# Gate logits of a fused attention, scan and expert kernel as eight more columns of the second attention's output product, in another order of steps

## The chip, the cores and the metric

One core of a Trainium2 chip (NeuronCore). The time is the device time of one execution in microseconds. The kernel before took 1658.18 us as the median of 3 runs (1657.03 to 1659.58).

## The reference

The input x is 64 sequences of 64 tokens with 256 channels, float32. Four parts follow one another, each row (token) independent except inside its own sequence:

- stream a: layer norm, 16-head attention with one key and value head, a bias table, a causal and a padding mask, output product (1024 to 256), layer norm with a gain;
- stream b: a gated state-space block (RMS norm, products in, a decay and a linear recurrence over 64 positions, gate, product out), added to x;
- stream c, first part: a second attention with normalised queries and keys and a bias that a small network computes from the distance of two positions; then `ln(out @ Wout, g_out)`, where `ln` subtracts the mean over 256 channels, divides by the standard deviation and multiplies by the gain;
- stream c, second part (experts): `logits = xt @ gate_w + gate_b` for 8 experts, the largest one is chosen, and the row becomes its expert's product `xt @ expert_w[e] + expert_b[e]`, added to the running x.

The change concerns the last layer norm and the logits: `xt = (o - mean(o)) * rstd * g_out` with `o = OT @ Wout`.

## The kernel before, in words

A tile is 128 rows, two whole sequences; there are 32 tiles. Each stream (a, b, c) is cut into named steps, and each step is a small function for one engine: c.W is the output product on TensorE, c.st2 its statistics on VectorE, c.rstd2 the reciprocal root on ScalarE, c.c the normalised rows on VectorE, c.ct their transposes on TensorE, c.cT and c.cl the copy in a high and a low float32r part, c.ex0 to c.ex3 the experts' products two at a time, c.lg the gate's product and its softmax preparation, c.le, c.oh and c.oT the choice of an expert, c.ac0 to c.ac7 the sums over experts, c.out and c.store the end. Stream b's E0 to E3 are products whose results ScalarE exponentiates (two outputs for E2 and E3, three for E0 and E1), u0 to u3 are GpSimd's products with them, b.m0 and b.m1 TensorE's products of u0, u1 and u2, u3, t0 to t3 VectorE's, y0 to y3 GpSimd's sums, and b.y its gate.

`ORDER` (line 107) is a list of steps per engine, written out by hand or a planner. `c.W@4` means: in iteration i the engine does step W of stream c for tile i - 4. Every engine runs its own list for iterations 0 to 36 in order, so the steps of several tiles interleave; engines meet through semaphores, one per stream and engine, whose values `Progress.at` works out from the order. `TURNS` (line 141) gives for each of the 8 PSUM banks which unit uses it in which turn, and which step frees it (`c.W@4>dve.cn`: VectorE's cn frees the bank). A unit waits in `banks.free` for the step that frees its predecessor. The hooks `before={...}` put the setup ahead of iteration 0, of iteration 2 (TensorE, ScalarE, VectorE) and of iteration 3 (GpSimd's folding of C's bias; SP's expert loads).

In iteration order TensorE's list begins at a.PT0, and c.W, b.z, a.xt, c.ct, b.yT, b.xiT, c.lg, c.ex0, b.out, b.a0, b.a1 follow one another near its end. The product `product` (line 631) runs three float32r passes (high x high, low weights x high, high weights x low) for each of two halves of the 256 channels, so that the gate's product for 8 experts is six instructions of 8 columns (lines 863 to 869). The output product c.W (line 738) is plain float32: 8 products of 256 columns, which the trace shows as 16 matmul passes. In the trace `c_c` and `acc` are the two buffers of the experts' sums, `c_c` being first the normalised row.

Lines that the steps touch: c.W 744, c.ct 860, the gate's product 634 to 636 with `gate_w`, c.rstd2 1016, c.lg on VectorE 1430 to 1438, c.cl 1427, gate parts in the setup 1599 and 1613, C's folding 1710 and 1714, E's exponentials 1111 and 1116, u 1688, y 1696 and the gate b.y 1702.

Of the kernel before, what the change touches and what calls it, by code (L numbers as in the profile page):

```python
# [1765 lines left out]
```

## Time and profile before

| | |
|---|---|
| median of 3 runs | 1658.18 us (1657.03 to 1659.58) |
| the profiled execution's own time | 1662.17 us |
| its span (first to last instruction) | 1660.3 us |
| mean granted TensorE clock | 0.963 of full |
| busy: TensorE matmul, weight load | 1483.6 us (89%), 1172.8 us (71%) |
| busy: VectorE, ScalarE, GpSimd | 1142.1 (69%), 1028.1 (62%), 860.0 us (52%) |
| DMA | 28.24 MB, 17 GB/s on average |

The page of the profile gives busy time by engine, the span in 40 slices, the chain that ended last and the costliest groups of instructions; the trace behind it answers for every instruction when it started, how long it took and what its engine waited for. An order of time lists one engine's instructions with their start from the beginning of the span; where a row ends in brackets, the engine was idle that long before it, and the arrow names what released it. Matmuls are pipelined: their modelled duration overlaps the next one's, so that differences of starts say more than durations.

### The profile page before, as it was taken

How to read it: one execution, taken by the hardware profiler on the slowest of the kernel's cores; microseconds unless marked ns; L12 is line 12 of the kernel's file. 1: busy time of each engine (PE TensorE's matmuls, PEld its weight loads, DVE VectorE, ACT ScalarE, POOL GpSimd, SP SyncE). 2: the span in 40 equal slices, each digit the busy share in tenths (PEclk: the TensorE clock that was granted, in tenths of full speed). 3: DMA queues.
4: the chain of work that ended last, by engine and by line, in shares of the span. 5: the costliest groups of instructions: out<-in, count | busy, mean ns of one | idle time of the engine just before them, and what ended most of it. 6: DMA issues, size and time to landing. Idle time of an engine off the chain costs nothing.

```text
span 1660.3 us, 37684 instructions
## 1 busy us (share of the span) xinstructions
PE 1483.6 (89%) x13903; PEld 1172.8 (71%) x13903; DVE 1142.1 (69%) x2622; ACT 1028.1 (62%) x2431; POOL 860.0 (52%) x552
## 2 busy tenths in 40 slices
PE   2277899999999999999999999999999999998865
PEld 2165777777877777777877777777877777776653
DVE  4635777777777777777777777777777777775533
ACT  1355666666666666666666666666666666666521
POOL 1025555655555555655555555655555555654421
PEclk9588999999999999999999999999999999999977
...
DMA packets 40378, 28.24 MB, mean 17 GB/s; under 512 B 19826, under 2 KB 38402, under 8 KB 40196
## 3 DMA queue, kind: packets, MB, share of 16 engines
...
q14 instruction: 69, 0.57, 0.1%
...
## 4 chain that ended last, share of the span: by engine, by line
DVE 35%; PE 24%; issue 15%; POOL 13%; ACT 8%; DVEq 1%; POOLq 0%; ACTq 0%
PE bank L744 7%; POOL c_prob L1648 4%; POOL c_prob L1657 4%; PE bank L734 2%; DVE a_xn L1228 2%; DVE a_prob L1297 2%; PE bank L721 2%; DVE c_c L1462 2%; DVE a_sum L1303 2%; PE bank L709 2%; DVE c_mx L1285 2%; DVE c_sum L1303 2%; PE bank L634 2%; ACT c_prob L995 2%; ACT Ef L1116 2%
## 5 line engine op out<-in xcount | busy, mean ns | idle before, releaser
L1663 POOL TENSOR_TENSOR a_prob<-a_prob,a_rden 128x1024 f32<-128x1024 f32 x32 | 62.8, 1963 | 330.3 <-DVE a_rden L1308 330.3
L1696 POOL TENSOR_TENSOR y<-y,u 128x512 f32<-128x512 f32 x128 | 165.7, 1295 | 21.8 <-DVE u L1402 11.0
L1116 ACT ACTIVATE Ef<-bank 64x512 f32<-64x512 f32 x256 | 150.6, 588 | 4.7
L1688 POOL TENSOR_TENSOR u<-xe,Ef 128x512 f32<-128x512 f32 x96 | 132.7, 1396 | 38.0 <-ACT Ef L1116 38.0
L1643 POOL TENSOR_TENSOR c_prob<-c_qT 128x1024 f32<-128x1024 f32 x32 | 60.6, 1893 | 162.5 <-ACT c_qT L970 162.5
L680 PE MATMUL bank<-a_xnT,a_wq 128*128 128x128 f32 x1024 | 129.7, 281 | 0.3 <-DVE c_prob L1278 0.3
L680 PEld LDWEIGHTS bank<-a_xnT,a_wq 128*128 128x128 f32 x1024 | 123.5, 194 | 6.0 <-DVE c_prob L1278 0.5
L1285 DVE TENSOR_REDUCE c_mx<-c_prob 128x16 f32<-128x1024 f32 x32 | 39.0, 1220 | 126.7 <-POOL c_prob L1657 126.7
L744 PE MATMUL bank<-c_wo,c_prob 128*128 128x256 f32 x512 | 119.7, 387 | 4.4 <-ACT c_prob L1010 4.4
L680 PE MATMUL bank<-c_xnT,c_wq 128*128 128x128 f32 x1024 | 122.8, 278 | 0.0
L1657 POOL TENSOR_TENSOR a_prob<-a_prob,a_mask 128x1024 f32<-128x1024 f32 x32 | 75.9, 2371 | 83.7 <-DVE a_prob L1274 83.7
L680 PEld LDWEIGHTS bank<-c_xnT,c_wq 128*128 128x128 f32 x1024 | 116.7, 192 | 2.2
L744 PE MATMUL bank<-a_wo,a_prob 128*128 128x256 f32 x512 | 115.8, 379 | 1.4 <-ACT a_prob L1010 1.4
L744 PEld LDWEIGHTS bank<-c_wo,c_prob 128*128 128x128 f32 x512 | 95.8, 192 | 27.2 <-DVE u L1406 12.6
L634 PE MATMUL bank<-w_e_hi,cT_hi 128*128 128x512 f32 x256 | 113.9, 445 | 0.0
L1648 POOL TENSOR_TENSOR c_prob<-c_prob,c_bias 128x1024 f32<-128x1024 f32 x32 | 76.0, 2374 | 71.7 <-DVE c_prob L1278 71.7
L744 PEld LDWEIGHTS bank<-a_wo,a_prob 128*128 128x128 f32 x512 | 96.8, 190 | 16.2 <-ACT a_prob L1010 2.2
L635 PE MATMUL bank<-w_e_lo,cT_hi 128*128 128x512 f32 x256 | 103.4, 404 | 0.0
L636 PE MATMUL bank<-w_e_hi,cT_lo 128*128 128x512 f32 x256 | 103.3, 403 | 0.0
L1010 ACT ACTIVATE c_prob<-bank,nv_col 64x512 f32<-64x512 f32 x128 | 83.9, 680 | 27.4 <-PE bank L734 25.8
L1406 DVE TENSOR_TENSOR u<-bank,Ef 64x512 f32<-64x512 f32 x128 | 88.1, 688 | 11.1 <-PE bank L829 7.3
L1010 ACT ACTIVATE a_prob<-bank,nv_col 64x512 f32<-64x512 f32 x128 | 83.9, 680 | 5.3 <-PE bank L734 2.9
...
## 6 DMA issues: line engine op xcount, KB each, us to landing
...
```

Of the source, the lines that this page charges most:

```text
L634: pe.matmul(out, lhs[0][:, k, :], rhs[0], start=first, stop=False)
L635: pe.matmul(out, lhs[0][:, k, :], rhs[1], start=False, stop=False)
L636: return pe.matmul(out, lhs[1][:, k, :], rhs[0], start=False, stop=last)
L680: mm = pe.matmul(bank(f"q{half}")[:, m * P:(m + 1) * P], X.wq[:, k, hp * P:(hp + 1) * P], X.xnT[:, k, :], start=k == 0, stop=k == KD - 1)
L744: mm = pe.matmul(bank("W")[:, 0:D], X.OT[:, hp, :], X.wo[:, hp, :], start=hp == 0, stop=hp == HP - 1)
L1010: act.activation(X.OT[part, :, b * S:(b + 1) * S], banks[f"{s}.O{half}"][part, :].rearrange("p (h i) -> p h i", h=HP), ACT.Identity, bias= ...
L1116: act.activation(Ef[l][seq, :], src, ACT.Exp, scale=-1.0).then_inc(a.done(f"E{l}{b}"), 1)
L1406: dve.tensor_tensor(tm[l][seq, :], bank[other, :], Ef[l][seq, :], ALU.mult)\
L1648: pool.tensor_tensor(X.prob[:, :, :], X.prob[:, :, :], X.bias[:, :, :], ALU.add)\
L1657: pool.tensor_tensor(X.prob[:, :, :], X.prob[:, :, :], X.mask[:, :].unsqueeze(1).broadcast_to([P, H, S]), ALU.add)\
L1688: pool.tensor_tensor(u[l][:, :], xi[:, :], (E0u if l == 0 else Ef[l])[:, :], ALU.mult)\
L1696: pool.tensor_tensor(y[:, :], y[:, :], tm[l][:, :], ALU.add).then_inc(g.done(f"y{l}"), 1)
```

## The change

The gate's product leaves TensorE's list. In the setup the gate weights are multiplied with g_out, their mean over the 256 channels is subtracted (so that subtracting the row's mean afterwards is not needed), and Wout times these centred weights, a 1024 x 8 matrix, is put beside Wout as columns 256 to 263. c.W then gives the unnormalised logits in the same pass, and VectorE multiplies them by rstd2 and adds gate_b in one operation that reads c.W's bank. For this the setup transposes Wout (16 transposes in 4 rounds, which ScalarE copies out), and multiplies (16 small products); TensorE, ScalarE and VectorE each wait for it at the end of their setup.

The order is new on all engines. The iteration is cut at another place (TensorE's list begins at b.a1 instead of a.PT0), GpSimd's lags are one higher, and within the cycle steps are moved. The bank of c.W is freed by VectorE's lb instead of cn, and c.ct takes its turn in that same bank.

```diff
 ORDER = {
     "pe": """
-        a.PT0@2 a.PT1@2 b.gt@3 c.S@4 c.qs@4 b.E0@3 b.E2@3 c.qt@4 a.O@2 a.kv@1 a.q0@1 b.E1@3 b.E3@3 c.oT@5
-        c.ex2@5 a.W@2 a.q1@1 c.ex3@5 b.G@3 a.S@1 c.PT0@4 c.PT1@4 b.m0@3 b.xt@2 c.O@4 b.m1@3 c.eb@5 b.x@2
-        c.W@4 b.z@2 a.xt@0 c.ct@4 b.yT@3 b.xiT@2 c.lg@4 c.ex0@4 b.out@3 b.a0@2 b.a1@2 c.xt@3 c.ex1@4 c.kv@3
-        c.q0@3 c.q1@3 c.kT@3""",
+        b.a1@3 c.xt@4 c.ex1@5 c.kv@4 c.q0@4 c.q1@4 a.PT0@2 c.kT@4 a.PT1@2 c.oT@5 b.gt@3 c.S@4 c.qs@4 c.qt@4
+        a.kv@1 a.O@2 b.E0@3 c.ex2@5 b.E1@3 b.E2@3 b.E3@3 a.q0@1 a.W@2 b.G@3 a.q1@1 b.m0@3 c.ex3@5 c.PT0@4
+        c.PT1@4 a.S@1 b.xt@2 c.O@4 b.m1@3 c.eb@5 b.x@2 c.W@4 b.z@2 b.yT@3 b.xiT@2 a.xt@0 c.ct@4 b.out@3
+        c.ex0@4 b.a0@2""",
     "act": """
-        c.O0@5 c.O1@5 b.xe@3 b.xs@3 c.rstd2@5 c.cT@5 b.ze@3 b.yT@4 a.xnT@1 b.xiT@3 a.expm@2 c.le@5 a.prob@2
-        b.zs@3 a.rstd@0 c.rstd@4 b.ae0@3 b.ae1@3 c.xnT@4 b.nl@3 c.ksq@4 c.kr@4 c.q0@4 c.q1@4 a.PT0@2 a.PT1@2
-        b.BT@3 c.qr@4 b.E0@3 a.O0@2 a.O1@2 b.E1@3 b.E2@3 c.expm@4 b.E3@3 c.prob@4 a.rstd2@2 c.oT@5 a.q0@1
-        a.q1@1 b.rms@2 c.PT0@4 c.PT1@4 b.xnT@2""",
+        b.ae0@3 c.xnT@4 b.zs@3 b.ae1@3 c.ksq@4 c.kr@4 c.q0@4 c.q1@4 a.PT0@2 a.PT1@2 b.nl@3 c.oT@5 c.qr@4
+        b.BT@3 a.O0@2 a.O1@2 b.E2@3 b.E3@3 b.E0@3 b.E1@3 c.expm@4 c.prob@4 a.rstd@0 a.q0@1 a.rstd2@2 a.q1@1
+        b.rms@2 c.PT0@4 c.PT1@4 b.xnT@2 c.O0@4 c.O1@4 b.xe@2 b.xs@2 c.rstd2@4 a.expm@1 b.yT@3 b.ze@2 c.cT@4
+        b.xiT@2 a.prob@1 c.le@4 c.rstd@3 a.xnT@0""",
     "dve": """
-        b.xi@3 c.c@5 c.cl@5 b.zg@3 a.sub@2 c.lg@5 b.xl@3 a.st@0 c.oh@5 c.ac0@5 b.x1@4 c.st@4 c.xn@4 a.den@2
-        b.ag@3 b.zi@3 a.xn@0 c.ac1@5 c.ac2@5 b.BC@3 c.ks@4 b.nh@3 a.mk@1 c.V@4 c.mk@4 c.ac3@5 c.K@4 c.qs@4
-        c.S0@4 c.S1@4 a.K@1 a.V@1 c.mx@4 c.sub@4 c.ac4@5 a.st2@2 c.den@4 c.ac5@5 c.ac6@5 a.c@2 c.ac7@5
-        b.Gm@3 b.xn@2 a.S0@1 a.S1@1 b.t1@3 b.yl@2 b.t0@3 b.t3@3 b.t2@3 c.out@5 b.xg@2 a.mx@1 c.st2@4""",
+        c.cl@5 b.xl@3 b.zg@3 c.oh@5 c.ac0@5 b.x1@4 c.st@4 c.xn@4 a.den@2 c.mk@4 c.ac1@5 c.ac2@5
+        b.BC@3 b.ag@3 b.zi@3 c.ac3@5 c.ks@4 c.K@4 a.st@0 c.V@4 c.qs@4 b.nh@3 c.S0@4 c.S1@4 a.K@1 a.V@1
+        a.mk@1 c.ac4@5 c.ac5@5 c.mx@4 c.sub@4 a.st2@2 b.Gm@3 c.den@4 a.c@2 b.t1@3 b.t0@3 b.xn@2 a.S0@1
+        a.S1@1 c.ac6@5 b.yl@2 b.t2@3 c.ac7@5 b.t3@3 b.xg@2 a.mx@1 c.out@5 c.st2@4 b.xi@2 a.xn@0 c.c@4 c.lg@4
+        a.sub@1""",
     "pool": """
-        b.y@3 a.norm@1 c.qsq@3 b.resid@2 b.dx@2 c.addb@3 c.addm@3 b.u0@2 b.u2@2 b.u1@2 c.norm@3 b.u3@2
-        a.addm@0 b.y0@2 b.y1@2 b.y2@2 b.y3@2""",
+        b.u1@4 b.u0@4 c.norm@5 b.u3@4 b.y0@4 b.y1@4 a.addm@2 b.y2@4 b.y3@4 b.y@4 a.norm@2 b.dx@3 c.qsq@4
+        b.resid@3 c.addb@4 c.addm@4 b.u2@3""",
     "sp": """
-        a.mask@1 b.xres@3 a.x@0 c.mask@3 c.store@5""",
+        a.mask@1 a.x@0 c.store@5 c.mask@2 b.xres@2""",
...
-        b.E0@3>act.E10 b.E3@3>act.E31 b.G@3>dve.Gm b.m0x@3>dve.t1 c.W@4>dve.cn c.ct@4>dve.cl c.ex0@4>dve.ac1""",
+        c.kT@4>dve.K1 c.S1@4>dve.S1 b.E2@3>act.E30 c.PT1@4>act.PT1 c.O1@4>act.O11 b.z@2>dve.zi""",
     7: """
-        b.gt@3>act.CD3 c.qt@4>act.qr_l b.E1@3>act.E11 c.ex3@5>dve.ac7 b.m0s@3>dve.t0 c.kv@3>dve.V""",
+        c.kv@4>dve.V b.E0@3>act.E10 c.ex3@5>dve.ac7 c.W@4>dve.lb c.ct@4>dve.cl""",
...
-            X.wo = sb(f"{s}_wo", [P, HP, D])
+            X.wo = sb(f"{s}_wo", [P, HP, D + (NE if s == "c" else 0)])
...
-                        mm = pe.matmul(bank("W")[:, 0:D], X.OT[:, hp, :], X.wo[:, hp, :],
+                        mm = pe.matmul(bank("W")[:, 0:X.wo.shape[2]], X.OT[:, hp, :], X.wo[:, hp, :],
                                        start=hp == 0, stop=hp == HP - 1)
...
-                def lg(t):
-                    pe.wait_ge(*banks.free("c.lg", t))
-                    pe.wait_ge(*dve.at("cl", t))
-                    for k in range(KD):
-                        mm = product(banks["c.lg"][:, 0:NE], cT, [w[:, k, :] for w in gate_w], k,
-                                     k == 0, k == KD - 1)
-                    mm.then_inc(p.done("lg"), 1)
...
+                        if n == 0:
+                            pe.wait_ge(*dve.at("cl", t))
...
+                pe.wait_ge(fold_dve, 1)
+                for k in range(KD):
+                    mm = pe.matmul(bank[0][:, 16:16 + NE], bias_ones[:, :].bitcast(F32), gate_w[:, k, :],
+                                   start=k == 0, stop=k == KD - 1)
+                mm.then_inc(fold_pe, 1)
...
+                pe.wait_ge(ld_c, n_ld[ld_c.name])
+                for r in range(4):
+                    if r >= 2:
+                        pe.wait_ge(fold_act, r - 1)
+                    for n in range(4):
+                        hp, k = 2 * r + n // 2, n % 2
+                        mm = pe.transpose(bank[1 + r % 2][:, n * P:(n + 1) * P], C.wo[:, hp, k * P:(k + 1) * P], ident)
+                    mm.then_inc(fold_pe, 1)
+                pe.wait_ge(fold_dve, 2)
+                pe.wait_ge(fold_act, 4)
+                for hp in range(HP):
+                    for k in range(KD):
+                        n = 2 * (hp % 2) + k
+                        mm = pe.matmul(bank[0][:, 64 + hp * NE:64 + (hp + 1) * NE], Ef[hp // 2][:, n * P:(n + 1) * P],
+                                       gate_w[:, k, :], start=k == 0, stop=k == KD - 1)
+                mm.then_inc(fold_pe, 1)
+                pe.wait_ge(fold_dve, 3)
...
+                for r in range(4):
+                    act.wait_ge(fold_pe, 2 + r)
+                    act.copy(Ef[r][:, :], mlp_bank[1 + r % 2][:, :]).then_inc(fold_act, 1)
+                act.wait_ge(fold_pe, 6)
...
-                    dve.wait_ge(*p.at("lg", t))
+                    dve.wait_ge(*act.at("rstd2", t))
                     dve.wait_ge(*d.at("oh", t - 1))
-                    dve.tensor_tensor(lb[:, :], banks["c.lg"][:, 0:NE], gate_b[:, :], ALU.add)\
-                       .then_inc(d.done("lb"), 1)
+                    dve.scalar_tensor_tensor(lb[:, :], banks["c.W"][:, D:D + NE], C.rstd2[:, :], gate_b[:, :],
+                                             ALU.mult, ALU.add).then_inc(d.done("lb"), 1)
...
+                dve.wait_ge(fold_pe, 6)
+                dve.tensor_copy(C.wo[:, :, D:], bank[0][:, 64:64 + HP * NE].rearrange("p (h n) -> p h n", h=HP))\
+                   .then_inc(fold_dve, 1)
```

## Rows read from the trace of the kernel before

**Rows 1.** Busy time of each engine over the steady stretch: us, then busy us and instructions by engine, granted clock, DMA share.

```profile
420.00:1400.00 980.00, 946.04 (x9108) 752.25 (x9107) 723.33 (x1657) 663.54 (x1573) 557.21 (x357) 1.00 0.04 10
```

**Rows 2.** TensorE in order of time, one period: start us, us, line, out<-in, count, idle before.

```profile
802.73 0.28 PE L634 MATMUL bank<-w_abc_hi,xiT_hi 128*128 128x272 f32 x1
...
812.79 1.16 PE L709 MATMUL bank<-c_K,c_qT 64*64 64x64 f32 x64
...
815.03 0.30 PE L698 MATMUL bank<-consts,qss 128*128 128x128 f32 x1
...
830.42 1.06 PE L721 MATMUL bank<-consts,c_prob 128*128 128x128 f32 x8 [0.51 <-POOL c_prob L1663]
...
836.85 3.69 PE L744 MATMUL bank<-c_wo,c_prob 128*128 128x256 f32 x16
840.19 0.58 PE L634 MATMUL bank<-w_in_hi,ynT_hi 128*128 128x512 f32 x1
...
842.52 0.41 PE L860 MATMUL bank<-consts,c_c 128*128 128x128 f32 x2 [0.38 <-DVE c_c L1324]
...
843.95 0.24 PE L634 MATMUL bank<-gate_w_hi,cT_hi 128*128 128x8 f32 x1
...
844.61 0.49 PE L634 MATMUL bank<-w_e_hi,cT_hi 128*128 128x512 f32 x1
...
849.46 0.29 PE L634 MATMUL bank<-w_abc_hi,xiT_hi 128*128 128x272 f32 x1
```

**Rows 3.** ScalarE in order of time, same period, same columns.

```profile
813.23 1.10 ACT L1097 COPY CD<-bank 32x128 f32<-32x128 f32 x4
815.37 0.18 ACT L977 ACTIVATE qr_l<-bank 128x16 f32<-128x16 f32 x1 [1.04 <-PE bank L698]
...
817.87 2.67 ACT L1010 ACTIVATE a_prob<-bank,nv_col 64x512 f32<-64x512 f32 x4
...
821.06 2.43 ACT L1116 ACTIVATE Ef<-bank 64x512 f32<-64x512 f32 x4
...
825.49 1.06 ACT L995 ACTIVATE c_prob<-c_prob 128x1024 f32<-128x1024 f32 x1
```

**Rows 4.** GpSimd in order of time, same period.

```profile
824.93 2.70 POOL L1688 TENSOR_TENSOR u<-xe,Ef 128x512 f32<-128x512 f32 x2 [1.18 <-ACT Ef L1116]
...
841.37 1.28 POOL L1702 TENSOR_TENSOR y<-y,ze 128x512 f32<-128x512 f32 x1
```

**Rows 5.** VectorE in order of time, same period.

```profile
841.84 0.54 DVE L1324 TENSOR_SCALAR c_c<-bank,c_mv,c_rstd 128x256 f32<-128x256 f32 x1
...
844.22 1.22 DVE L1297 TENSOR_TENSOR a_prob<-a_prob,a_mx 128x1024 f32<-128x1024 f32 x1
...
845.88 0.68 DVE L1369 TENSOR_TENSOR xiT_lo<-bank,xiT_hi 128x512 fp32r<-128x512 f32 x1
```

**Rows 6.** Groups of VectorE instructions, 420 to 1400 us: busy us, mean ns.

```profile
L1228 DVE TENSOR_SCALAR a_xn<-a_xin,a_mv,a_rstd 128x256 f32<-128x256 f32 x21 | 29.3, 1393 | 0.0
...
L1228 DVE TENSOR_SCALAR c_xn<-x,c_mv,c_rstd 128x256 f32<-128x256 f32 x21 | 8.7, 413 | 12.6 <-ACT c_rstd L936 12.6
```

**Rows 7.** ScalarE in order of time, setup.

```profile
63.05 0.71 ACT L1192 ACTIVATE w_e_hi<-c_qT,g_out_col 128x512 fp32r<-128x512 f32 x1
```

**Rows 8.** VectorE in order of time, setup.

```profile
69.85 1.23 DVE L1297 TENSOR_TENSOR a_prob<-a_prob,a_mx 128x1024 f32<-128x1024 f32 x1
```

**Rows 9.** TensorE in order of time, after the setup.

```profile
76.06 1.94 PE L721 MATMUL bank<-consts,a_prob 128*128 128x128 f32 x8 [16.55 <-POOL a_prob L1663]
```

**Rows 10.** GpSimd in order of time, fill.

```profile
136.39 1.90 POOL L1710 TENSOR_TENSOR c_bias<-c_bias,c_null_swapped 128x1024 f32<-128x1024 f32 x1
138.37 2.34 POOL L1714 TENSOR_TENSOR c_bias<-c_bias,consts 128x1024 f32<-128x1024 f32 x1
```

**Rows 11.** TensorE in order of time, drain.

```profile
1595.45 0.34 PE L634 MATMUL bank<-gate_w_hi,cT_hi 128*128 128x8 f32 x1 [0.57 <-DVE cT_lo L1427]
...
1596.72 0.77 PE L634 MATMUL bank<-w_e_hi,cT_hi 128*128 128x512 f32 x1
```

More of the change, by code:

```diff
@@ L142 @@
     0: """
-        a.PT0@2>act.PT0 a.O0@2>act.O01 a.W@2>dve.cn c.O1@4>act.O11 b.xiT@2>dve.xl c.xt@3>act.xnT
-        c.q0@3>act.q0""",
+        c.ex1@5>dve.ac3 a.O1@2>act.O11 b.G@3>dve.Gm c.PT0@4>act.PT0 b.m1x@3>dve.t3 a.xt@0>act.xnT""",
     1: """
-        a.PT1@2>act.PT1 c.qs@4>dve.qs a.kv@1>dve.V c.ex2@5>dve.ac5 a.S0@1>dve.S0 b.m1x@3>dve.t3
-        a.xt@0>act.xnT b.a0@2>dve.Bt""",
+        a.PT1@2>act.PT1 a.q0@1>act.q0 a.S1@1>dve.S1 c.eb@5>dve.out b.yT@3>act.yT c.ex0@4>dve.ac1""",
     2: """
-        a.O1@2>act.O11 a.q1@1>act.q1 c.PT1@4>act.PT1 c.O0@4>act.O01 c.lg@4>dve.lb b.a1@2>dve.Ct""",
+        c.xt@4>act.xnT a.PT0@2>act.PT0 c.S0@4>dve.S0 c.ex2@5>dve.ac5 a.W@2>dve.cn b.x@2>dve.xi
+        b.xiT@2>dve.xl""",
     3: """
-        c.S1@4>dve.S1 a.q0@1>act.q0 c.PT0@4>act.PT0 b.xt@2>dve.yl b.x@2>dve.xi b.yT@3>act.yT""",
+        b.a1@3>dve.Ct c.qs@4>dve.qs a.kv@1>dve.V b.m0s@3>dve.t0 b.xt@2>dve.yl """,
     4: """
-        b.E2@3>act.E30 a.S1@1>dve.S1 c.eb@5>dve.out b.out@3>dve.x1 c.ex1@4>dve.ac3 c.kT@3>dve.K1""",
+        c.q0@4>act.q0 c.oT@5>act.oT c.qt@4>act.qr_l a.O0@2>act.O01 b.E3@3>act.E31 a.q1@1>act.q1
+        a.S0@1>dve.S0 b.m1s@3>dve.t2 b.out@3>dve.x1""",
     5: """
-        c.S0@4>dve.S0 c.oT@5>act.oT b.m1s@3>dve.t2 b.z@2>dve.zi c.q1@3>act.q1""",
+        c.q1@4>act.q1 b.gt@3>act.CD3 b.E1@3>act.E11 b.m0x@3>dve.t1 c.O0@4>act.O01 b.a0@2>dve.Bt""",
     6: """
-        b.E0@3>act.E10 b.E3@3>act.E31 b.G@3>dve.Gm b.m0x@3>dve.t1 c.W@4>dve.cn c.ct@4>dve.cl c.ex0@4>dve.ac1""",
+        c.kT@4>dve.K1 c.S1@4>dve.S1 b.E2@3>act.E30 c.PT1@4>act.PT1 c.O1@4>act.O11 b.z@2>dve.zi""",
     7: """
-        b.gt@3>act.CD3 c.qt@4>act.qr_l b.E1@3>act.E11 c.ex3@5>dve.ac7 b.m0s@3>dve.t0 c.kv@3>dve.V""",
+        c.kv@4>dve.V b.E0@3>act.E10 c.ex3@5>dve.ac7 c.W@4>dve.lb c.ct@4>dve.cl""",
 }
@@ L402, in build @@
         qr = sb("qr", [P, H])
-        gate_w = parts("gate_w", [P, KD, NE])
+        gate_w = sb("gate_w", [P, KD, NE])
         gate_b = sb("gate_b", [P, NE])
@@ L461, in build @@
         split_in, split_abc = sem("split_in"), sem("split_abc")
+        fold_dve, fold_pe, fold_act = sem("fold_dve"), sem("fold_pe"), sem("fold_act")
         prep_nk, prep_nk_pe, prep_nk_act = sem("prep_nk"), sem("prep_nk_pe"), sem("prep_nk_act")
@@ L563, in load_weights @@
                     part = slice(b * S, (b + 1) * S)
-                load(sp, ld_c, C.wo[:, :, :], ins["L0_cond2_Wout"].rearrange("(k p) n -> p k n", p=P))
+                load(sp, ld_c, C.wo[:, :, 0:D], ins["L0_cond2_Wout"].rearrange("(k p) n -> p k n", p=P))
                 load(sp, ld_c, g_out_col[:, :], col(ins["L0_cond2_g_out"]))
@@ L889, in eb @@
                       .then_inc(p.done("eb"), 1)
-                return {"ct": ct, "lg": lg, "oT": oT, "eb": eb} | {f"ex{n}": ex(n) for n in range(NE // 2)}
+                return {"ct": ct, "oT": oT, "eb": eb} | {f"ex{n}": ex(n) for n in range(NE // 2)}
             pe.wait_ge(ld_const, n_ld[ld_const.name])
@@ L922, in setup_bc @@
                 pe.wait_ge(split_e, KD * NE // 2)
-                pe.wait_ge(split_c, 3)
+                pe.wait_ge(split_c, 1)
                 pe.wait_ge(b_e_split, 2)
@@ L1016, in rstd2 @@
                     act.wait_ge(*dve.at("mv2", t))
-                    act.wait_ge(*dve.at("cn", t - 1))
+                    act.wait_ge(*dve.at("cn" if s == "a" else "lb", t - 1))
                     rstd_of(X, t, X.mv2, X.rstd2_l, X.rstd2, "rstd2_l", "rstd2")
@@ L1522, in _ @@
                     w_bc_staged[:, :, n * NST:(n + 1) * NST], None) for n in range(2)]
-            gate_chunks = [(gate_w[0][:, k, :], gate_w[1][:, k, :], gate_w_staged[:, k, :], g_out_col[:, k:k + 1])
-                           for k in range(KD)]
             def setup_decay():
@@ L1598, in setup_bc @@
                 turned(1)
-                high(gate_chunks, split_c)
+                for k in range(KD):
+                    mm = dve.tensor_scalar(gate_w[:, k, :], gate_w_staged[:, k, :], g_out_col[:, k:k + 1], None, ALU.mult)
+                mm.then_inc(fold_dve, 1)
                 dve.wait_ge(b_e_split, 1)
@@ L1606, in setup_bc @@
                 dve.wait_ge(prep_nk_pe, 1)
+                dve.wait_ge(fold_pe, 1)
                 dve.tensor_scalar(nk_ss[:, :], bank[0][:, 0:1], 1.0e-24, None, ALU.max).then_inc(prep_nk, 1)
@@ L1611, in setup_bc @@
                 dve.tensor_copy(m_posT, bank[1][0:H, 0:P]).then_inc(d.done("posT"), 1)
-                dve.wait_ge(split_c, 1)
-                low(gate_chunks, split_c)
+                dve.wait_ge(fold_pe, 1)
+                dve.wait_ge(fold_dve, 1)
+                for k in range(KD):
+                    mm = dve.scalar_tensor_tensor(gate_w[:, k, :], bank[0][:, 16:16 + NE], -1.0 / D, gate_w[:, k, :],
+                                                  ALU.mult, ALU.add)
+                mm.then_inc(fold_dve, 1)
                 dve.wait_ge(prep_nk, 3)
@@ L1625, in setup_bc @@
                 dve.wait_ge(prep_c, 1)
-                dve.wait_ge(split_c, 3)
+                dve.wait_ge(split_c, 1)
                 dve.wait_ge(split_in, 3)
```

1 line of the change is left out of this document (added).

## The prediction

> **What bounds the kernel now.** I read the busy time of a stretch with its clock first, then TensorE's order of time over one period, and then what the other engines do inside that period. Over the steady stretch TensorE is busy for 96.5% of the time at full clock, VectorE for 74%, ScalarE 68%, GpSimd 57% [rows 1]. That the busiest engine is TensorE doesn't say that it never waits: one period lasts 849.46 - 802.73 = 46.73 us [rows 2], and summing its steps at their unstalled spacing I get about 44. So there are two prices: what TensorE must do (the gate product is part of it), and some 2.7 us of short waits, which an order can shorten or lengthen. (Spacings named below without a group are start to start in the views of that same period, unstalled.) Cut at four starts, the period is: b.a1 to c.S 10.06, c.S to c.PT0 17.63, c.PT0 to c.W 6.43, c.W to the next b.a1 12.61 us [rows 2]. About 28 iterations have all three streams (4 to 31), so 0.1 us of a period is 2.8 us of the kernel; the rest is fill, setup and drain.
>
> **The change, part by part.**
>
> 1. *The gate product goes.* Six products, 844.61 - 843.95 = 0.66 us of TensorE per tile [rows 2]. c.W gets 264 columns for 256: 8/256 of its 3.34 us, 0.10 us [rows 2]. Below nothing isn't possible for added columns; if the narrow part cost as much as the gate product itself the other end is 0.66. I take 0.10, since the same instructions stream it. The gate's bias and rescaling stay one VectorE operation.
>
> 2. *c.W to b.a1.* VectorE now does a.xn between st2/xi and c.c, and lg and a.sub between c.c and cl. c.ct used to start 5.67 us after c.W [rows 2]; now later by 0.10 (wider product), 0.33 (a.xn at the spacing of a 413 ns operation) [rows 6] and 0.1 (c.ct shares a bank with c.W and waits for lb): 6.2. TensorE has yT, xiT and a.xt to do before it and gets there at the same moment, so the old wait of 0.38 before c.ct goes. Then b.out, moved ahead of c.ex0, covers until 8.0. cl's start: c.c at 842.52 - 841.84 = 0.68 ahead of the old c.ct, so at about 5.4; then 0.5, and sub and lg together 845.88 - 844.22 = 1.66 [rows 5]; cl itself 0.42 and 0.15 of signalling give c.ex0 at 8.13. With it and b.a0 (1.58 and 1.63) b.a1 starts at 11.34: 1.27 less than before. Half of that is the gate, half waits.
>
> 3. *b.a1 to c.S.* c.kT no longer waits for its bank (0.4), but c.S then waits for c_K: 0.18 less.
>
> 4. *c.S to c.PT0.* Here the new order costs. Both E steps that stood between c.qs and c.qt are gone from there, so c.qt still starts 2.24 us after c.S and TensorE merely waits for qss. ScalarE has qr_l 0.34 later [rows 2, 3]. What follows on ScalarE before c.prob is now: BT and CD (1.26; before, done while it waited for c.qt) [rows 3], four a.O copies (2.70), which can't start before 4.95 because a.kv now stands ahead of a.O, then all ten exponentials of E2, E3, E0, E1 at 0.607 (2.43 for four) [rows 3]. That ends at 4.95 + 2.70 + 6.07 = 13.7. c.prob starts at 13.86; before at 825.49 - 812.79 = 12.70 [rows 2, 3]. By the softmax chain c.PT0 is 1.16 late. But E0 and E1 are last, and their products u1 and u0 on GpSimd (2.70 for two) [rows 4] come before b.m0: 13.8 + 2.70 + 0.14 = 16.6, where TensorE stands from 14.9 on. b.m0 (1.02) and c.ex3 (1.52) follow, so c.PT0 starts at 19.17 instead of 17.63: 1.54 more. Bounds: 0.8 (TensorE's pure work, if ScalarE kept up as before) and 2.2.
>
> 5. *c.PT0 to c.W.* a.S moves behind c.PT0, and b.xn behind t1 and t0; b.xt waits about 0.3, c.W for the c.O copies about 0.45. 6.61 for 6.43: 0.18 more.
>
> Per period: 1.54 + 0.18 - 1.27 - 0.18 = +0.27 us, or 47.0. Times 28: +7.6 us. Each of the four terms is good to perhaps 0.2, so 0.3 to 0.4 on the sum, 10 us.
>
> 6. *Setup.* ScalarE is through its expert scaling at 63.8 [rows 7], VectorE goes on with tiles at 69.85 [rows 8], and the first transposes start at 76.06 [rows 9]. Added on that path: four copies (0.5 each) alternating with transposes at 0.24 (1.94 for eight) [rows 9], then 16 small fp32 products, 32 passes. At the low clock a pass like that takes (1596.72 - 1595.45)/6 = 0.21 us [rows 11], so 6.8 us, at full clock half. a.sub and its exponential move ahead of the setup and are saved behind it (2.4). The transposes of a.PT0 for tile 0 then start at about 79.3, 3.2 later; bounds 0 and 5. The reload of the gate parts was short and is replaced by equally short ones. On SP the tile loads move ahead of the expert loads by one, and the x load waits for a mask written early in VectorE's iteration; it has 5 us until a.st, against 2.7 to land.
>
> 7. *Fill.* GpSimd's lags are one higher, so its C bias folding (1.90 + 2.34 us) [rows 10], which stood between y3 and the gate of tile 0 with everything behind it waiting, now falls into idle time at about 78. The y adds come later by about 1. So 3.2 of gain, and setup and fill cancel (range -4 to +5).
>
> 8. *Drain.* In the last two iterations the gate product lies on the chain: 1.27 us at the low clock [rows 11] and 0.66: -1.9.
>
> **Sum:** 7.6 + 0 - 1.9 = +5.7 us. Against the profiled execution's own time (1662.17 for a span of 1660.3) 1667.9; that execution is 4.0 above the median, so 1664 as a median.
>
> **Rivals.**
>
> *Faster: ScalarE's stretch isn't late.* If the exponentials run up against TensorE less than I reckon (a.O served earlier, E ahead of its wait), the 1.54 shrinks. For it: ScalarE is only 68% busy [rows 1]; against: my count leaves it 1 us idle in that stretch. It decides at the start of c.PT0: below 18.97 us after c.S the kernel isn't slower, below 18.85 it is faster by more than 0.2%. With half of the loss gone, 0.77 a period: -0.50 x 28 - 1.9 = -16, 1642. With all gone about 1622.
>
> *Slower still: the lock on a.xn.* The same operation takes 1393 ns for a.xn and 413 for c.xn [rows 6]; a.xn runs while GpSimd normalises, c.xn doesn't. So far nothing waited for a.xn. In its new place c.c, c.ct and c.ex0 do, and GpSimd's y gate (841.37, 1.28 long) [rows 4] ends only about 0.2 to 0.5 before it by my count. If it overlaps, 0.98 a period: +27, 1691. It decides whether a.xn begins before that gate ends. The Trainium skill (SBUF — State Buffer, Who interferes with whom) says that VectorE's tensor_scalar in a two-port mode and GpSimd exclude each other for a whole instruction; the trace agrees, with those 1393 against 413 ns. By that rule the collision would be all or nothing, not a slight slowing.
>
> *The saving isn't where it seems.* c.ex0 waits for cl, and cl for sub and lg, so the gate's 0.66 is only partly TensorE's to save; and setup may cost 5 with no cover from the folding. Then 28 x 0.35 + 5 - 1.9 = +13: 1671.
>
> **How the numbers follow.** A measurement here tells about 0.2% (3.3 us) from no change. My own sum (0.45): 1655 to 1674; of it 0.32 slower, 0.11 same, 0.02 faster. ScalarE on time (0.33): 0.30 faster, 0.03 same. The lock (0.12): slower. Saving hidden and setup dear (0.10): 0.07 slower, 0.03 same. Together faster 0.32, same 0.17, slower 0.51. The range 1640 to 1688 leaves out the lower part of the second case (0.10) and the upper of the third (0.07). Cases of both signs hold much of the chance, hence the own range of the likeliest beside it.
>
> **What would show it.** A period of 47.0 between equal starts; a wait of 1.7 us before b.m0 for u0; c.prob 1.1 us later after c.S than before; c.ct without a wait; b.out ahead of c.ex0 and 11.3 us from c.W to b.a1; no waits for banks at c.kT; the C folding before 90 us and the wait of TensorE for y in the fill down by 3 us. I'd be wrong if b.m0 starts without a wait, if a.xn takes over 1 us, or if the first a.PT0 starts before 75 or after 82.

## The result and the profile after

The changed kernel took 1637.12 us (median of 4 runs, 1636.96 to 1637.65) beside 1658.39 us for the kernel before (4 runs): ratio 0.988, 95% interval 0.9869 to 0.9892. It is 21 us faster; the forecast was 1664, slower by 6, in a range of 1640 to 1688.

| | before | after |
|---|---|---|
| profiled execution, span | 1662.17, 1660.3 us | 1637.16, 1635.2 us |
| mean granted clock | 0.963 | 0.967 |
| busy: TensorE, VectorE | 1483.6, 1142.1 us | 1446.6, 1213.3 us |
| busy: ScalarE, GpSimd | 1028.1, 860.0 us | 1018.7, 856.6 us |

The steady stretch of the changed kernel, in the columns of [rows 1]:

```profile
420.00:1400.00 980.00, 926.62 (x9049) 747.76 (x9048) 785.11 (x1672) 661.29 (x1587) 559.21 (x359) 1.00 0.05 11
```

TensorE's busy time falls by 19 us and VectorE's grows by 62, yet the kernel is faster. VectorE's extra time is in operations that take longer in their new places beside GpSimd: the mask's conversion takes 1665 ns on average for 195 in the kernel before, and the last operation of a.c 1738 for 858. The mask alone is half of the 62 us, and nobody waits for it in the steady stretch; a.c leads to yn, for which TensorE now waits 0.29 us a period. TensorE also stands idle longer than before, 2.5 us of a period for 1.6, but has less to do. One period of TensorE's order of time, the lines that answer to [rows 2]; the first is c.S, then c.qt, b.m0, c.PT0, c.W, c.ct, and the next c.S:

```profile
799.95 1.16 PE L711 MATMUL bank<-c_K,c_qT 64*64 64x64 f32 x64 [0.39 <-ACT a_qT L1018]
...
802.19 0.30 PE L700 MATMUL bank<-consts,qss 128*128 128x128 f32 x1 [0.51 <-DVE qss L1285]
...
815.97 1.09 PE L831 MATMUL bank<-u,Gm 64*64 64x512 f32 x8 [1.02 <-POOL u L1718]
...
818.48 1.03 PE L723 MATMUL bank<-consts,c_prob 128*128 128x128 f32 x8
...
825.21 3.80 PE L746 MATMUL bank<-c_wo,c_prob 128*128 128x264 f32 x16 [0.33 <-ACT c_prob L1028]
...
831.33 0.38 PE L862 MATMUL bank<-consts,c_c 128*128 128x128 f32 x2
...
846.28 0.93 PE L711 MATMUL bank<-c_K,c_qT 64*64 64x64 f32 x48 [0.39 <-ACT a_qT L1018]
```

The period is 846.28 - 799.95 = 46.33 us for 46.73. The wait that the prediction named is there: TensorE stands 1.02 us before b.m0 for GpSimd's u. What leads to it, on ScalarE (four copies of a.O, then the ten exponentials in parts, then c.prob) and on GpSimd (u2, u1, u0, c.norm), answering to [rows 3, 4]:

```profile
804.70 2.68 ACT L1028 ACTIVATE a_prob<-bank,nv_col 64x512 f32<-64x512 f32 x4
807.28 2.43 ACT L1134 ACTIVATE Ef<-bank 64x512 f32<-64x512 f32 x4
...
811.94 1.19 ACT L1134 ACTIVATE Ef<-bank 64x512 f32<-64x512 f32 x2
813.16 0.22 ACT L1009 ACTIVATE c_expm<-c_mx 128x16 f32<-128x16 f32 x1
813.28 1.04 ACT L1013 ACTIVATE c_prob<-c_prob 128x1024 f32<-128x1024 f32 x1
```

```profile
809.75 1.27 POOL L1718 TENSOR_TENSOR u<-xe,Ef 128x512 f32<-128x512 f32 x1
813.21 1.28 POOL L1718 TENSOR_TENSOR u<-xe,Ef 128x512 f32<-128x512 f32 x1 [2.18 <-ACT Ef L1134]
814.44 1.27 POOL L1718 TENSOR_TENSOR u<-xe,u 128x512 f32<-128x512 f32 x1
816.15 1.90 POOL L1693 TENSOR_TENSOR c_prob<-c_prob,c_rden 128x1024 f32<-128x1024 f32 x1 [0.44 <-DVE c_rden L1331]
```

To see where 25.0 us of span went I cut both spans at GpSimd's normalisations, one per tile and attention: the first of a, the first of c, the 30th of c (29 periods later), the last of c, the end. e1 is a second profile of the kernel before, e2 the change in the old order (both below).

| us | before | e1, before again | e2, old order | after |
|---|---|---|---|---|
| start to the first of a (setup) | 73.99 | 70.43 | 74.55 | 73.06 |
| to the first of c (fill) | 100.19 | 100.39 | 95.97 | 93.95 |
| 29 periods | 1355.07 | 1355.60 | 1344.33 | 1344.40 |
| last two (drain) | 100.74 | 100.26 | 97.11 | 95.48 |
| tail | 30.26 | 30.21 | 28.32 | 28.36 |

Less than half of the gain is in the steady stretch (10.7 us). The setup, as dear as it was made, ends earlier than in the first profile, and that has a cause of its own. VectorE scales the first attention's weights while GpSimd folds its bias table. The kernel before, first profile, VectorE:

```profile
13.88 0.41 DVE L1484 TENSOR_SCALAR a_wkk<-a_qT,a_g 128x64 f32<-128x64 f32 x2
14.20 0.24 DVE L1485 TENSOR_SCALAR a_wv<-a_qT,a_g 128x64 f32<-128x64 f32 x1
...
15.03 2.05 DVE L1484 TENSOR_SCALAR a_wkk<-a_qT,a_g 128x64 f32<-128x64 f32 x2
17.00 2.33 DVE L1485 TENSOR_SCALAR a_wv<-a_qT,a_g 128x64 f32<-128x64 f32 x1
```

and GpSimd beside it:

```profile
14.85 2.02 POOL L1710 TENSOR_TENSOR a_bias<-a_bias,a_null_swapped 128x1024 f32<-128x1024 f32 x1 [14.40 <-DMA a_bias<-in_fside_16xSxS]
16.95 2.34 POOL L1714 TENSOR_TENSOR a_bias<-a_bias,consts 128x1024 f32<-128x1024 f32 x1
```

The same two operations take 0.41 and 2.05, 0.24 and 2.33 us. In the changed kernel's profile VectorE began 0.74 us earlier (a load had landed sooner) and was nearly through when GpSimd started (14.86 and 14.78): the last two took 0.41 and 0.25, and everything behind was about 4.5 us earlier. That isn't the change's doing, as e1 shows.

### The profile page after: what moved, and what is told of

Its sections match the earlier page's. It is cut to its first block, busy times and chain, and to the rows that moved or that the text cites. A ratio compares the mean times of both kernels' runs of the same rounds, so it can differ in the third digit from the quotient of the medians.

```text
span 1635.2 us, 37414 instructions
## 1 busy us (share of the span) xinstructions
PE 1446.6 (88%) x13763; PEld 1159.5 (71%) x13763; DVE 1213.3 (74%) x2623; ACT 1018.7 (62%) x2435; POOL 856.6 (52%) x552
## 4 chain that ended last, share of the span: by engine, by line
PE 59%; ACT 14%; issue 13%; DVE 11%; POOL 2%; SPq 1%; DMA 1%; DVEq 0%; POOLq 0%; ACTq 0%
PE bank L746 12%; PE bank L682 9%; PE bank L636 5%; PE bank L638 5%; PE bank L637 5%; PE bank L736 4%; ACT c_prob L1028 4%; PE bank L847 4%; ACT Ef L1134 2%; PE bank L666 2%; DVE c_sum L1326 2%; PE bank L711 2%; DVE u L1429 2%; ACT a_qT L1018 2%; ACT c_prob L1013 2%
## 5 line engine op out<-in xcount | busy, mean ns | idle before, releaser
L1718 POOL TENSOR_TENSOR u<-xe,Ef 128x512 f32<-128x512 f32 x96 | 128.2, 1335 | 78.5 <-ACT Ef L1134 78.5
L746 PE MATMUL bank<-c_wo,c_prob 128*128 128x264 f32 x512 | 125.1, 399 | 14.1 <-ACT c_prob L1028 14.1
L952 ACT ACTIVATE c_rstd_l<-c_mv,eps 128x1 f32<-128x1 f32 x64 | 18.9, 295 | 144.5 <-DVE c_mv L1235 144.5
L831 PE MATMUL bank<-u,Gm 64*64 64x512 f32 x512 | 70.0, 615 | 43.9 <-POOL u L1718 31.7
```

Of the source, the lines that this page charges most:

```text
L746: mm = pe.matmul(bank("W")[:, 0:X.wo.shape[2]], X.OT[:, hp, :], X.wo[:, hp, :], start=hp == 0, stop=hp == HP - 1)
L831: mm = pe.matmul(banks[f"b.m{pair}{unit}"][side * S:(side + 1) * S, :], Gm[seq, l, :], u[l][seq, :], start=True, stop=True)
L1718: pool.tensor_tensor(u[l][:, :], xi[:, :], (E0u if l == 0 else Ef[l])[:, :], ALU.mult)\
```

## Experiments

Ratios are against runs of the kernel before on the same chip, whose median was 1655.5 to 1656.4 us in these; the changed kernel's own ratio is 0.988. "Period" is the steady one.

**e1. The kernel before again.** No edit.

> The kernel before, unchanged, with a second profile. In the first profile VectorE's last scalings of the first attention's weights took 2.05 and 2.33 us beside GpSimd's bias folding, and 0.41 and 0.25 us in the profile of the changed kernel, where VectorE was 0.74 us earlier; the first mask add on GpSimd then stood at 33.85 against 29.29 us. Theory A, chance of a landing: the collision comes in some executions only; if it is absent here, the mask add is at about 29.5 and the span near 1656 instead of 1660. Rival B, it is fixed by the program: 2.05 and 2.33 again, span 1660 and the device time near 1662.

Measured: 1654.74 us (10 runs, 1652.4 to 1658.7). In the profile VectorE is early and free of the collision:

```profile
14.27 0.41 DVE L1484 TENSOR_SCALAR a_wkk<-a_qT,a_g 128x64 f32<-128x64 f32 x2
14.60 0.25 DVE L1485 TENSOR_SCALAR a_wv<-a_qT,a_g 128x64 f32<-128x64 f32 x1
```

The span is 1656.9, the first normalisation at 70.43 for 73.99. Theory A: the collision is chance; of the 13 profiles of this study in which it could come it stands in three (the first one, e8 and e11). Against e1 the change gains 1656.9 - 1635.2 = 21.7 us of span, which fits the medians' 21.3, and the setup is 2.6 us dearer. That 2.6 carries chance too: of the profiles free of the collision, the eight with the changed kernel's setup have their first normalisation at 71.40 to 73.12, the two with before's at 69.25 (e10) and 70.43.

**e2. The algorithm alone, in the old order.** Beside these lines the bank turns are before's, with lb freeing c.W's bank.

```diff
-        c.W@4 b.z@2 a.xt@0 c.ct@4 b.yT@3 b.xiT@2 c.lg@4 c.ex0@4 b.out@3
+        c.W@4 b.z@2 a.xt@0 c.ct@4 b.yT@3 b.xiT@2 c.ex0@4 b.out@3
-        b.xi@3 c.c@5 c.cl@5 b.zg@3 a.sub@2 c.lg@5 b.xl@3
+        b.xi@3 c.c@5 c.lg@5 c.cl@5 b.zg@3 a.sub@2 b.xl@3
```

> The gate columns and the setup fold of the change, but the order and the bank turns of the kernel before (only the gate step is taken from TensorE's list and VectorE's gate step stands right behind c.c, since the bank of c.W now waits for it). Theory A, the product's own time is saved: per period 0.66 less 0.10 for wider products, so 46.2 against 46.74 us; 28 x -0.54 = -15, setup +5 (the fold, with the softmax step still behind it), drain -4: -14, about 1644. Rival B, the new order makes the gain and the gate step's 0.6 on VectorE ahead of cl eats the saving: period 46.6 to 46.8, about 1658.

Measured: 1643.45 us, ratio 0.9921 (0.9906 to 0.9936). Theory A. The gate columns alone bring the whole steady gain: 46.36 a period, like the changed kernel. 0.56 was counted and 0.39 came, because c.ct now waits 0.42 us for lb. The order adds nothing in the steady stretch; the rest, 1643 to 1637, came in setup, fill and drain (table); how much of that is the order's is taken up under steps 7 and 8.

**e3. The gate's TensorE time put back, in the new order.**

```diff
+                            for k in range(KD):
+                                product(banks["c.ct"][:, D:D + NE], cT, [w[:, k, 0, 0:NE] for w in w_e], k,
+                                        k == 0, k == KD - 1)
```

> The changed kernel with six more products of eight columns on TensorE, at the head of c.ex0, whose result nobody reads: the gate product's TensorE time put back alone, in the new order. Theory A, TensorE's time is the price in full: 46.35 + 0.66 = 47.0 us a period, 28 x 0.66 + 3 x 1.27 = +22, about 1659: as slow as before. Rival B, waits behind it take most of it up: under +0.3 a period, under 1647.

Measured: 1660.66 us, ratio 1.0031 (1.0021 to 1.0042), 47.02 a period. Theory A: 0.67 a period, in full. With a gate product the new order would be slower than the old one (47.02 for 46.74; e3 also has the eight wider columns, 0.10).

**e4. E0 and E1 first,** so that b.m0 needn't wait.

```diff
-        b.BT@3 a.O0@2 a.O1@2 b.E2@3 b.E3@3 b.E0@3 b.E1@3 c.expm@4 c.prob@4
+        b.BT@3 a.O0@2 a.O1@2 b.E0@3 b.E1@3 b.E2@3 b.E3@3 c.expm@4 c.prob@4
-        b.u1@4 b.u0@4 c.norm@5 b.u3@4 b.y0@4
+        c.norm@5 b.u2@4 b.u3@4 b.y0@4
-        b.resid@3 c.addb@4 c.addm@4 b.u2@3
+        b.resid@3 c.addb@4 c.addm@4 b.u0@3 b.u1@3
```

> The changed kernel with ScalarE's exponentials in the order E0, E1, E2, E3 and GpSimd's products in the order u0, u1, norm, u2, u3. Theory A (my step 4: b.m0 waits for u0, which comes last): the wait of 1.02 before b.m0 goes; c.PT0 is then set by the normalisation, whose VectorE reciprocal is ready 15.86 us after c.S, so it starts at about 18.2 after c.S for 18.53: -0.3 a period, -8 us, 1629. Rival B: u2 and u3 come late instead and b.m1 or the y gate waits; no change or slower, 1637 to 1645.

Measured: 1648.22 us, ratio 0.9946 (0.9927 to 0.9965): 11 slower than the changed kernel, 46.76 a period. A miss, and not by rival B. The wait before b.m0 did go. But u0 now starts as VectorE computes the row maxima, and u1 runs over the clamp behind them (a 128x16 operation, line 1310; min, median, max ns over the tiles):

```profile
L1310 DVE TENSOR_SCALAR a_mx<-a_mx x32: 174/175/178, 33.4 to 1484.7; 128x16 f32<-128x16 f32 x32
L1310 DVE TENSOR_SCALAR c_mx<-c_mx x32: 174/1201/1244, 156.7 to 1608.5; 128x16 f32<-128x16 f32 x32
```

The whole softmax chain of the second attention stands behind that clamp. TensorE now waits 0.22 us before a.q1, 0.66 before c.PT0 and 0.65 for yn before b.xt (medians).

**e5. The same with u1 held back until the clamp is done.**

```diff
+                        if l == 1:
+                            pool.wait_ge(*C.dve.at("mx0", t - 1))
```

> e4 with one wait more: GpSimd starts u1 only when VectorE has clamped the row maxima of the second attention. Without the wait that clamp (128x16) took 1.24 us in e4 and 0.17 in the changed kernel, and ended with GpSimd's product. Theory A, the two exclude each other and that is all that made e4 slow: the clamp takes 0.17 again, c.prob starts about 12.9 to 13.3 after c.S for 13.67, the period falls from 46.76 to 46.0 to 46.35: 1628 to 1637. Rival B, the clamp's time isn't from GpSimd, or the loss of e4 is elsewhere (u2 and u3 late): period stays at 46.7, 1648.

Measured: 1637.57 us, ratio 0.9884 (0.9863 to 0.9905). One wait put in made the kernel 11 us faster than e4: the clamp is back at its time,

```profile
L1310 DVE TENSOR_SCALAR c_mx<-c_mx x32: 174/175/177, 157.9 to 1599.9; 128x16 f32<-128x16 f32 x32
```

so the exclusion is shown. The period (46.48) is a little above theory A's range and no better than the changed kernel's: c.PT0 came 0.27 earlier, but c.PT0 to c.W grew from 6.73 to 7.12, since b.xt then waits 0.64 for yn. So the clamp was not all that made e4 slow, as theory A had it: of a period it cost 0.28 (46.76 to 46.48), and the 0.39 behind c.PT0 was there in e4 already. yn comes from a.c, whose last operation ends 0.28 us after GpSimd's normalisation of c in the steady tiles of both kernels and of e4, e5, e6, e11 and e12.

**e6. c.prob ahead of E3.** (e5 with `b.E2@3 c.expm@4 c.prob@4 b.E3@3`.)

> e5 with c.expm and c.prob ahead of the step E3 (three exponentials) on ScalarE. Theory A (the softmax chain on ScalarE sets c.PT0 once b.m0 doesn't wait): c.prob at 12.6 to 12.7 after c.S for 13.33 in the changed kernel, c.PT0 at 17.5 to 17.9 for 18.53, the period 45.6 to 45.8: -0.6 to -0.8 x 28, about 1615 to 1622. Rival B: E3 late delays u3 and b.m1 or the y gate, and the period stays at 46.0 or above, 1628 or more.

Measured: 1675.92 us, ratio 1.0113 (1.0095 to 1.013). c.prob did start 12.6 after c.S, and it was the dearest kernel of all, with a period of 48.46: a miss. TensorE:

```profile
830.75 0.65 PE L805 MATMUL bank<-CD,BTt 128*64 128x256 f32 x4
833.33 0.94 PE L682 MATMUL bank<-a_xnT,a_wq 128*128 128x128 f32 x6 [1.93 <-ACT Ef L1134]
```

a.q1 has its turn in the bank that E3's exponentials free, and the late E3 holds it for 1.93 us.

**e7. a.xn under GpSimd's y gate,** the forecast's lock on a.xn, made to happen.

```diff
-        c.out@5 c.st2@4 b.xi@2 a.xn@0 c.c@4 c.lg@4
+        c.out@5 a.xn@0 c.st2@4 b.xi@2 c.c@4 c.lg@4
```

> The changed kernel with a.xn ahead of st2 and xi on VectorE, so that it is issued about 0.8 us before GpSimd's y gate ends (in the changed kernel it starts 0.6 after that). Theory A (the lock of my third rival): a.xn takes about 1.0 to 1.3 us for 0.41, st2 starts 0.6 to 0.9 later, c.ct and c.ex0 0.3 to 0.6 later; the period 46.35 + 0.3 to 0.6, 1646 to 1655. Rival B (no exclusion): a.xn takes 0.41 inside VectorE's idle 0.27 before st2, c.c comes 0.1 to 0.3 earlier, and the period is 46.2 to 46.35, 1633 to 1637.

Measured: 1646.79 us, ratio 0.9941 (0.9925 to 0.9958), 46.70 a period; a.xn took 1060 ns (median) for 403. Theory A. The rival was real; in the change it is missed by 0.6 us, since the y gate ends at 829.60 and a.xn begins at 830.19.

**e8. Without the fold in the setup** (transposes, copies, 32 narrow passes left out; the columns are zero).

> The changed kernel without the fold of the gate weights into the columns: the eight transposes, four copies and 32 narrow fp32 passes of the setup are left out and the columns are zero, so the experts are chosen by the gate's bias alone. Theory A: the fold stands on the path in the setup, 71.1 - 66.5 = 4.6 us between VectorE's last scaling and the end of the fold: the first GpSimd normalisation at about 68.5 for 73.06, 1632.5. Rival B: it is covered (something else ends at the same time): the normalisation less than 1 us earlier, 1636.

Measured: 1633.82 us (4 runs, 1630 to 1642), ratio 0.987 (0.984 to 0.9899). Its profiled execution had the collision at the start (2.14 and 2.35 us) and its first normalisation at 72.73; less the 3.6 us that the collision cost between the first profile and e1, 69.2 for 73.06. So the fold costs about 3.9; e11, which has both the fold and the collision, has that normalisation at 77.31, 4.6 after e8's. Theory A by the profiles, 3.9 to 4.6. The runs scatter too much to show it by themselves: their interval holds the changed kernel's 0.988.

**e9. C's folding put back ahead of the y gate.** (GpSimd's list gets a step for tile 0 between `b.y3@4` and `b.y@4`.)

> The changed kernel with GpSimd's folding of the second attention's bias put back where the kernel before has it: behind y3 and ahead of the y gate of tile 0. Theory A (my step 7): its 1.90 + 2.35 us stand on the path again, the products that wait for y come 4.2 us later, the first normalisation of the second attention at about 171 for 167.0: 1641. If the whole gain of the fill (6.3 us between the two kernels' first normalisations of the first and second attention) hung on it, 1643. Rival B: something else ends there too; under 2 us, 1637 to 1639.

Measured: 1645.23 us, ratio 0.9936 (0.9917 to 0.9956); the first normalisation of c at 170.47 for 167.00, and 97.35 for 93.95 after the first one of a. Theory A in the profile, 3.4 us. Its runs were 8 us above the changed kernel's and its span (1641.7) 6.5: 3.1 of the 6.5 lie in drain and tail, which the edit doesn't touch (97.20 for 95.48, 29.75 for 28.36), at a lower granted clock (0.86 for 0.91 in the first of the two last periods, 0.72 for 0.74 in the tail).

**e10. The collision at the start made impossible, in the kernel before.**

```diff
                 pool.wait_ge(ld_bias, n_ld[ld_bias.name])
+                pool.wait_ge(prep_a, 1)
                 fold_bias(A)
```

> The kernel before with GpSimd's folding of the first attention's bias held back until VectorE has scaled its weights: the collision at the start made impossible. Theory A: it costs 4.2 to 4.6 us of the head in the executions that have it (two of ten profiles so far) and nothing in the others, so the spread of 1653 to 1660 shrinks on the upper side and the median falls by 0 to 2 us, 1654 to 1656; in the profile VectorE's two scalings take 0.41 and 0.25 us. Rival B: the wait delays the first mask add itself, and every execution is 1 us or more slower.

Measured: 1654.9 us (10 runs, 1652.9 to 1657.8), ratio 0.9999 (0.9988 to 1.001); before 1652.6 to 1659.6 in 15 runs. The wait costs nothing, and the spread stays nearly as it was: the collision is rare, and other things scatter as much. That it fills the upper end is left open.

**e11. E3 ahead of c.prob, E2 behind it:** E2's bank is wanted later than E3's.

```diff
-        b.BT@3 a.O0@2 a.O1@2 b.E2@3 b.E3@3 b.E0@3 b.E1@3 c.expm@4 c.prob@4
+        b.BT@3 a.O0@2 a.O1@2 b.E0@3 b.E1@3 b.E3@3 c.expm@4 c.prob@4 b.E2@3
```

(with e4's GpSimd list and e5's wait; u2 and u3 wait for E2's results)

> e6 with E3 ahead of c.expm and c.prob and E2 behind them. In e6 the late E3 held the bank that a.q1 on TensorE wants next (it waited 1.93 us); E2's bank is wanted next by c.PT1, some 3 us later. Theory A: the wait before a.q1 goes, c.prob stays at 12.6 after c.S and c.PT0 starts at 17.4 to 17.9 for 18.53: period 45.5 to 45.9, 1613 to 1625. Rival B: the yn chain of the scan (a.c on VectorE waits for ScalarE's rstd2, which stands behind E2) sets c.W instead: period 46.2 to 46.5, 1633 to 1640.

Measured: 1615.96 us, ratio 0.9757 (0.9739 to 0.9776): it beats both kernels, though its profile has the collision. Theory A; c.PT0 starts 17.53 us after c.S without a wait, the period is 45.72. TensorE:

```profile
792.08 1.16 PE L711 MATMUL bank<-c_K,c_qT 64*64 64x64 f32 x64 [0.39 <-ACT a_qT L1018]
...
807.14 1.09 PE L831 MATMUL bank<-u,Gm 64*64 64x512 f32 x8
809.66 1.03 PE L723 MATMUL bank<-consts,c_prob 128*128 128x128 f32 x8
```

**e12. a.rstd2 ahead of E2 too.** (e11 with `c.prob@4 a.rstd2@2 b.E2@3 a.rstd@0 a.q0@1 a.q1@1`.)

> e11 with ScalarE's rstd2 of the first attention ahead of E2. In e11 VectorE waited 0.97 us for it before a.c, and TensorE 0.64 us for yn before b.xt. Theory A (the lock): a.c's second operation (128x256, all in SBUF) took 1.75 us in the changed kernel and ended 0.3 after GpSimd's normalisation, 0.57 beside it in e6's free stretch. Started a little earlier it only waits out the normalisation: about 1.6 to 1.8 us for 0.71, yn at the same time as before, the period 45.7, 1612 to 1617. Rival B (no exclusion here): a.c ends 0.9 earlier, the wait before b.xt goes, the period 45.1 to 45.4, under 1608.

Measured: 1616.04 us, ratio 0.9754 (0.9741 to 0.9768), period 45.75. Theory A: VectorE starts a.c earlier and gains nothing, because its second operation only waits out the normalisation (VectorE, then GpSimd):

```profile
759.19 1.76 DVE L1353 TENSOR_TENSOR a_c<-a_c,a_g_out 128x256 f32<-128x256 f32 x1
```

```profile
758.76 1.91 POOL L1693 TENSOR_TENSOR c_prob<-c_prob,c_rden 128x1024 f32<-128x1024 f32 x1 [1.78 <-DVE c_rden L1331]
```

Its median over the tiles is 1757 ns, in e11 706, and TensorE's wait for yn is 0.65 us in both.

## Why the prediction was wrong

Two things failed. Step 4 put the stretch from c.S to c.PT0 0.64 us a period too long, and that turned the sign: with it put right the sum gives 1646 us, faster and still in the range. Fill and drain (steps 7 and 8) then brought about 8 us more than was counted, and only that took the time below 1640. The rival "ScalarE's stretch isn't late" (0.33, 1642 with half of the loss gone) comes nearest; that its 1642 lies close to 1637 is partly luck, since 0.90 of its 1.54 remained and fill and drain made up the difference.

Measured against e1, the undisturbed profile of before, the sum stood at +5.7 us and came to -21.7: 18.8 of the 27.4 between them are steady, 4.7 drain, 3.2 fill, 0.6 setup.

The steady stretch, cut at starts of TensorE (for the third column at the product that ends b.a0; medians of 20 periods):

| us | c.S to c.PT0 | c.PT0 to c.W | c.W to b.a0's end | to c.S | period |
|---|---|---|---|---|---|
| before | 17.64 | 6.43 | 12.46 | 10.17 | 46.71 |
| after | 18.53 | 6.73 | 11.08 | 9.99 | 46.35 |
| e2, old order | 17.64 | 6.44 | 11.97 | 10.31 | 46.36 |
| e3, dead gate | 18.53 | 6.73 | 11.76 | 9.99 | 47.01 |
| e4 | 18.57 | 7.12 | 11.08 | 9.99 | 46.76 |
| e5 | 18.26 | 7.12 | 11.08 | 9.99 | 46.48 |
| e7 | 18.54 | 6.73 | 11.42 | 9.99 | 46.69 |
| e11 | 17.53 | 7.12 | 11.08 | 9.99 | 45.72 |

- **Step 1, the gate's 0.66:** right as TensorE's time; e3 shows 0.67 in the new order. The eight columns cost 0.10 as counted (c.W to the next product 3.44 us for 3.34).
- **Step 2, c.W to b.a1, -1.27:** -1.40 (12.61 to 11.21). c.ct went without a wait, b.out covered cl, a.xn took 0.41.
- **Step 3, -0.18:** -0.19.
- **Step 4, c.S to c.PT0, +1.54: the step that failed, by its size.** It came to +0.90 (17.63 to 18.53). The mechanism was right to the last link: the E steps late, u0 last, TensorE standing before b.m0. But four terms in a row were each taken a little long: a.O's first copy at 4.75 after c.S for 4.95, four copies 2.58 for 2.70, ten exponentials 5.85 (807.28 to 813.13) for 6.07, and u1 and u0 with their signals 2.84 (813.13 to 815.97) for 2.92. They add up, since all four err on the same side: 0.20 + 0.12 + 0.22 + 0.08 = 0.62 of the 0.64 missed. For two of them the rows show how. The prediction took all ten exponentials at 0.607, a row's length divided by its count; eight are indeed followed by the next after about 0.61, but behind each of the two that write `u` the next starts after 0.49, in the changed kernel (809.73 to 810.23, 811.45 to 811.94) as in before (820.57 to 821.06). And the 2.70 for two of GpSimd's products was read where the first of them had started while VectorE's subtraction over 128x1024 was running (824.02, 1.22 long): it took 1.46 us for 1.28. In the changed kernel the two take 2.50 (813.21 to 815.71), 0.20 less; the signals around them took 0.34 for 0.22, which leaves the 0.08. The prediction gave each of the four stretches 0.2, and 29 periods make 18 us of 0.64. The place from which its first rival decides was right: faster if c.PT0 starts below 18.85 us after c.S; it starts at 18.53.
- **Step 5, +0.18:** +0.30.
- **The sum per period:** +0.27 counted, -0.40 came in the periods shown (-0.36 by the medians). e2 and e3 split it: the algorithm brings all of it, and what the new order loses against e2 before c.W (0.89 and 0.29) it makes up behind it (0.89 and 0.32).
- **Step 6, setup, +3.2:** +2.6 against e1, give or take the 1 to 2 us by which setups of the same code differ (e1). The end of the fold shows the stall that was counted, TensorE first, then VectorE:

```profile
64.03 6.97 PE L932 MATMUL bank<-gate_w,Ef 128*128 128x8 f32 x32 [0.77 <-ACT Ef L1220]
```

```profile
71.13 0.23 DVE L1658 COPY c_wo<-bank 128x64 f32<-128x64 f32 x1 [4.69 <-PE bank L932]
```

  32 passes took 6.97 us for 6.8. The starts that the prediction set as a mark (79.3; it came at 75.10) counted from a profile with the collision in it: its own rows [rows 7 to 9] were 3 to 4 us late by chance. Between the first profile and the changed kernel's the dearer setup is hidden behind the collision that is absent: 73.99 to 73.06 looks like a saving.
- **Step 7, fill, -3.2:** -6.4. C's folding is worth 3.4 (e9); 3.2 was counted, after 1 for the later y adds. The rest isn't from the order at all: e2, with before's order and its late folding, gains 4.4 in the same stretch, and e9, with the late folding in the new order, only 3.0. TensorE was granted more clock there, for which the prediction had no term. The same window in the first profile, e1, e2 and the changed kernel (columns as in [rows 1]; the clock is the third number from the end):

```profile
100.00:130.00 30.00, 24.65 (x202) 18.69 (x202) 12.55 (x31) 18.84 (x42) 10.49 (x8) 0.77 0.05 11
```

```profile
100.00:130.00 30.00, 24.18 (x200) 17.63 (x200) 12.91 (x28) 16.60 (x36) 13.39 (x10) 0.83 0.05 11
```

```profile
100.00:130.00 30.00, 23.04 (x209) 16.58 (x210) 16.86 (x36) 19.63 (x43) 13.74 (x10) 0.94 0.05 11
```

```profile
100.00:130.00 30.00, 24.51 (x214) 19.05 (x214) 15.34 (x35) 18.71 (x42) 13.88 (x10) 0.92 0.00 1
```

  The clock is on one of its two levels (1.2 and 2.4 GHz) at a time, and these numbers are means over the window. That the clock is what e2 gained by shows in equal instructions: the 24 products of `w_abc` with `xiT`, at 97.56 to 103.13 in e1, start 0.23 us apart there (the lower level) and 0.12 to 0.13 apart in e2 (101.09 to 104.17), 2.5 of the 4.4 us. Over the whole fill the mean is 0.83 or 0.84 in the three profiles of before's order and algorithm (first, e1, e10; 100.2 to 100.4 us) and 0.89 in e2 and the changed kernel. The length of the setup isn't the reason: the first profile's was 0.9 us longer than the changed kernel's and had the low clock, and e8, without the fold, fills in 94.00 us at a mean of 0.89 like the changed kernel (93.95). What moved the grant stays open.
- **Step 8, drain, -1.9:** -1.85 in the tail alone, by e2 and the changed kernel alike, at the same granted clock (0.73 before, 0.74 after). But the two periods ahead of it, which were costed as steady ones, gained 3.2 in e2 and 4.8 in the changed kernel. With stream a gone TensorE waits there, and the gate's products stood on the chain with their waits; the granted clock of the last of these periods rose as well, from 0.77 to 0.82, and no run separates the two. The 1.6 between e2 and the changed kernel isn't shown to be the order's: e8 and e9 have the new order and take 96.66 and 97.20 us there, like e2's 97.11, at 0.85 or 0.86 in the first of the two periods where the changed kernel's profile has 0.91. Nor is the tail steady: e4, e5, e6 and e8 take 32.0 to 32.4 us for it at a granted clock of 0.65 or 0.66.
- **The lock rival** (0.12, slower) didn't decide, by 0.6 us; e7 shows it at about a third of the price given (+0.35 for 0.98): a.xn was issued 0.38 us into the gate of 1.28 and took 1.06 us for 0.40, and of these 0.66 a period shows 0.35; the rest fits the 0.27 for which VectorE had stood idle before st2. The same lock holds the clamp in e4 and a.c in e12.
